# Two-layer block: softmax's transposed probabilities put on the diagonal by DMA instead of by copies, and the values' products moved ahead of both up units

### What does this kernel compute?

```python
def _L0_ffn_ref(hidden_states, ...):                 # x: (32 batches, 32 tokens, 256)
    x = _rmsnorm(hidden_states, ln1_w)
    # _attention: 16 heads of 16, causal, within a batch of 32 tokens
    scores = einsum('bqhd,bkhd->bhqk', q, k) / sqrt(16)
    probs = softmax(where(causal, scores, min))
    out = einsum('bhqk,bkhd->bqhd', probs, v)
    attn = out @ Wo.T
    mod = 0.1 * tanh(attn @ A)
    h = _rmsnorm(residual, ln2_w)
    gate = silu(h @ W_in_base.T + mod * (h @ A) @ B)
    up = h @ W_up_base.T
    return residual + (gate * up) @ W_down.T

x = x + L0_ffn(L0_cond(x))        # L0_cond: a 32x32 weight per batch, gathered
x = x + L1_ffn(L1_cond(x))        # L1_ffn: a mixture of 16 experts, top 4, and a shared expert
```

### Which lines change?

Each of the four squares-by-heads strips of `exT` (32 partitions, 512 values) is moved to its place on the diagonal by a DMA of the sync engine's queue, and no longer by VectorE and ScalarE. `exd` becomes batch-major: [128, 2, 4 batches, 512], so that each partition's part is one contiguous row, and the products read 64 values from each of the four batches; the evictions of the result follow that order of columns. TensorE's products of tile u-2 stand directly behind the scores of tile u+1, ahead of the first up unit. Of the eight DMAs that fill DRAM, four are asked for before the first tile, and the other four one by one behind the strips of tiles 0 to 3.

```diff
-        exd = sb("exd", [P, 2, HEADS, P])
+        exd = sb("exd", [P, 2, 4, 512])
...
-        def on_diagonal(copy, done, u, b4s):
-            for b4 in b4s:
-                ins = copy(exd[SEQ * b4:SEQ * b4 + SEQ, u % 2, :, SEQ * b4:SEQ * b4 + SEQ],
-                           exT[SEQ * b4:SEQ * b4 + SEQ, u % 2, :].rearrange("p (h q) -> p h q", q=SEQ))
-            ins.then_inc(done, 1)
...                                        # the sync engine
+            def diagonal(u):
+                sp.wait_ge(exT_ready, u + 1)
+                if u >= 2:
+                    sp.wait_ge(pv_ready, u - 1)
+                for b4 in range(4):
+                    at = slice(SEQ * b4, SEQ * b4 + SEQ)
+                    sp.dma_start(exd[at, u % 2, b4, :], exT[at, u % 2, :]).then_inc(exd_moved[u % 2], 16)
...
-            for s in range(0, SLOT_TILES, 8):
-                n = min(8, SLOT_TILES - s)
+            def fill_slots(g):
+                s, n = 8 * g, min(8, SLOT_TILES - 8 * g)
                 sp.dma_start(slots_d[s * P:(s + n) * P, :].rearrange("(s p) c -> p s c", p=P),
                              spread(fill[:], 1, n)).then_inc(filled, 16)
-            for a in range(2):
-                sp.dma_start(sum_d[a].rearrange("(s p) d -> p s d", p=P),
-                             spread(fill[:, 0:D], 1, TILES + 1)).then_inc(sum_zeroed, 16)
+            for g in range(4):
+                fill_slots(g)
+            for u in range(TILES):
+                diagonal(u)
+                if u < 2:
+                    sp.dma_start(sum_d[u].rearrange("(s p) d -> p s d", p=P),
+                                 spread(fill[:, 0:D], 1, TILES + 1)).then_inc(sum_zeroed, 16)
+                elif u < 4:
+                    fill_slots(u + 2)
...                                        # ScalarE: its diagonal(u) and the calls are gone
             def even_heads(u):
                 act_e.wait_ge(pv_ready, u + 1)
-                o = bank[4 + u % 2][:, :].rearrange("p (c e q) -> p c e q", c=KC, e=2)
-                A(attnT[:, :, P * u:P * u + P], o[:, :, 0, :], ACT.Copy, ...)
+                o = bank[4 + u % 2][:, :].rearrange("p (c b e q) -> p c b e q", c=KC, e=2, q=SEQ)
+                A(attn_of(u), o[:, :, :, 0, :], ACT.Copy, ...)
...                                        # VectorE: its diagonal(u) and the calls are gone
             def turn(u):
                 dve.wait_ge(normed, u + 1)
                 if u >= 2:
-                    dve.wait_ge(exd_act, u - 1)
+                    dve.wait_ge(exd_moved[u % 2], 64 * (u // 2))
                 V.transpose(exT[:, u % 2, :], ex[:, u % 3, :]).then_inc(exT_ready, 1)
...                                        # TensorE
             def pv(u):
-                pe.wait_ge(exd_act, u + 1)
-                pe.wait_ge(exd_dve, u + 1)
+                pe.wait_ge(exd_moved[u % 2], 64 * (u // 2 + 1))
                 pe.wait_ge(v_kept, 4) if u < 2 else pe.wait_ge(attn_ready, u - 1)
                 for c in range(KC):
                     for j in range(4):
                         ins = MM(bank[4 + u % 2][SEQ * j:SEQ * j + SEQ, 256 * c:256 * c + 256],
                                  v_sb[:, u, P * c + SEQ * j:P * c + SEQ * j + SEQ],
-                                 exd[:, u % 2, 8 * c + 2 * j:8 * c + 2 * j + 2, :].rearrange("p e q -> p (e q)"),
+                                 exd[:, u % 2, :, 256 * c + 64 * j:256 * c + 64 * j + 64],
                                  start=True, stop=True)
                 ins.then_inc(pv_ready, 1)
             for u in range(TILES):
                 if 2 <= u + 1 < TILES:
                     scores(u + 1)
-                up_unit(2 * u)
                 if u >= 2:
                     pv(u - 2)
+                up_unit(2 * u)
                 up_unit(2 * u + 1)
```

More of the change, by code:

```diff
@@ L308, in program @@
         kx_act, kx_dve = sem("kx_act"), sem("kx_dve")
-        scored, shifted, exped, summed, normed, exT_ready, exd_act, exd_dve, pv_ready, attn_even, attn_ready = map(
-            sem, ("scored", "shifted", "exped", "summed", "normed", "exT_ready", "exd_act", "exd_dve", "pv_ready",
+        scored, shifted, exped, summed, normed, exT_ready, pv_ready, attn_even, attn_ready = map(
+            sem, ("scored", "shifted", "exped", "summed", "normed", "exT_ready", "pv_ready",
                   "attn_even", "attn_ready"))
+        exd_moved = [sem(f"exd_moved{r}") for r in range(2)]
         woa_mm, woa_ready, up_mm, up_ready, ha_mm, mod_mm, mod_act, m_ready, m_lo = map(
@@ L352, in half, with attn_of @@
             return slice(HALF * h, HALF * h + HALF)
+        def attn_of(u):
+            return attnT[:, :, P * u:P * u + P].rearrange("p c (b q) -> p c b q", q=SEQ)
         def mask_k(op, done, g, c, heads):
@@ L660, in exp @@
                 A(ex[:, u % 3, :], ex[:, u % 3, :], ACT.Exp).then_inc(exped, 1)
[L662 to L668, removed]
             def even_heads(u):
                 act_e.wait_ge(pv_ready, u + 1)
-                o = bank[4 + u % 2][:, :].rearrange("p (c e q) -> p c e q", c=KC, e=2)
-                A(attnT[:, :, P * u:P * u + P], o[:, :, 0, :], ACT.Copy, scale=K["pair_of"][:, 0:1]).then_inc(attn_even, 1)
+                o = bank[4 + u % 2][:, :].rearrange("p (c b e q) -> p c b e q", c=KC, e=2, q=SEQ)
+                A(attn_of(u), o[:, :, :, 0, :], ACT.Copy, scale=K["pair_of"][:, 0:1]).then_inc(attn_even, 1)
             keep_qv(0)
@@ L704, in _ @@
                 keep_up(2 * u)
-                if u:
-                    diagonal(u - 1)
                 keep_up(2 * u + 1)
@@ L722, in _ @@
                     down_high(u - 4)
-            diagonal(TILES - 1)
             even_heads(TILES - 2)
@@ L1002, in turn @@
                 if u >= 2:
-                    dve.wait_ge(exd_act, u - 1)
+                    dve.wait_ge(exd_moved[u % 2], 64 * (u // 2))
                 V.transpose(exT[:, u % 2, :], ex[:, u % 3, :]).then_inc(exT_ready, 1)
[L1006 to L1012, removed]
             def odd_heads(u):
                 dve.wait_ge(attn_even, u + 1)
-                o = bank[4 + u % 2][:, :].rearrange("p (c e q) -> p c e q", c=KC, e=2)
-                a_ = attnT[:, :, P * u:P * u + P]
-                V.scalar_tensor_tensor(a_, o[:, :, 1, :], K["pair_of"][:, 1:2], a_, ALU.mult, ALU.add).then_inc(attn_ready, 1)
+                o = bank[4 + u % 2][:, :].rearrange("p (c b e q) -> p c b e q", c=KC, e=2, q=SEQ)
+                a_ = attn_of(u)
+                V.scalar_tensor_tensor(a_, o[:, :, :, 1, :], K["pair_of"][:, 1:2], a_, ALU.mult, ALU.add).then_inc(attn_ready, 1)
             V.tensor_tensor(res[:], hn[:], res[:], ALU.add)
```

### What does the profiler show before the change?

The page is one execution under the profiler, slowest core; times in us unless marked ns, Lnnn a source line. Parts: engine busy times, 40 slices in busy tenths (PEclk is TensorE's granted clock), DMA queues, the critical chain, the costliest instruction groups (busy, mean ns, idle before and its releaser), DMA issues.

```text
span 377.3 us, 6867 instructions
## 1 busy us (share of the span) xinstructions
PE 311.3 (83%) x1953; PEld 253.7 (67%) x1954; DVE 240.2 (64%) x646; ACT 195.3 (52%) x431; POOL 162.2 (43%) x125
## 2 busy tenths in 40 slices
PE   0779899898959999899799990599999999999800
PEld 0368665546439898797588890488788888888600
DVE  2379588888375565716998972476566666666405
ACT  1566777798464444347376833245455555555400
POOL 7500014155200242000177878926566666666630
PEclk9989989999999999999999996589999999999955
DMA  5398992002198000300134365227677777777476
GB/s 150 95 360 270 323 333 76 0 2 80 43 330 329 0 3 0 78 0 2 33 130 140 138 204 203 67 61 112 115 109 123 122 114 124 117 119 118 56 142 233
DMA packets 44079, 47.68 MB, mean 126 GB/s; under 512 B 4938, under 2 KB 42378, under 8 KB 44058
## 3 DMA queue, kind: packets, MB, share of 16 engines
q1 hardware_dynamic: 35497, 36.40, 30.7%
q0 software_dynamic: 8560, 11.02, 18.6%
HBM read 26.19 MB, written 21.22 MB: 126 GB/s over the span
## 4 chain that ended last, share of the span: by engine, by line
PE 48%; DVE 12%; DMA 12%; issue 11%; POOL 9%; ACT 6%; SPq 1%; POOLq 0%; DVEq 0%; ACTq 0%
PE bank L1312 34%; POOL slots_d L563 8%; DMA sum_d<-y,dest 7%; PE bank L1638 4%; PE bank L1606 3%; PE bank L1629 2%; DVE g_sb L1070 2%; DMA sums_in<-sum_d 1%; DVE dn_l L1257 1%; PE bank L1415 1%; DMA wgath<-in_cond_w,cond_rows 1%; ACT exd L668 1%; DVE kx L977 1%; POOL wgath L505 1%; PE bank L1366 1%
## 5 line engine op out<-in xcount | busy, mean ns | idle before, releaser
L584 POOL DMA_INDIRECT sum_d<-y,dest x47 | 73.4, 1562 | 44.7 <-DMA sum_d<-y,dest 18.8
L563 POOL DMA_INDIRECT slots_d<-rows,slot x32 | 36.3, 1133 | 12.8 <-issue 9.4
L1312 PE MATMUL bank<-e_gu_h,e_in_h 128*128 x94 | 35.7, 380 | 1.0 <-DVE e_in_l L1230 0.8
L853 ACT ACTIVATE y<-bank,wd 128x256 f32<-128x256 f32 x47 | 22.3, 475 | 23.7 <-PE bank L1638 23.7
L514 POOL TENSOR_TENSOR ex<-ex,rtotal 128x512 f32<-128x512 f32 x8 | 8.4, 1051 | 57.7 <-DVE rtotal L998 57.7
L1606 PE MATMUL bank<-consts,slot_rows 128*128 128x128 f32 x94 | 19.3, 289 | 15.7 <-DMA slot_rows<-slots_d 12.8
L1312 PE MATMUL bank<-e_gu_h,e_in_l 128*128 x94 | 31.3, 333 | 0.0
L1312 PE MATMUL bank<-e_gu_l,e_in_h 128*128 x94 | 31.2, 332 | 0.0
L846 ACT ACTIVATE sil<-bank 128x176 f32<-128x176 f32 x47 | 14.9, 317 | 29.2 <-PE bank L1312 29.2
L1606 PEld LDWEIGHTS bank<-consts,slot_rows 128*128 128x128 f32 x94 | 12.6, 146 | 23.6 <-DMA slot_rows<-slots_d 15.7
L1638 PE MATMUL bank<-e_dn,actT 88*128 x94 | 28.0, 379 | 0.0
(11 more groups left out here) (270 smaller groups left out, 1005.6 us busy)
## 6 DMA issues: line engine op xcount, KB each, us to landing
slot_rows<-slots_d SPq DMA_DIRECT2D x47, 144.0 KB, 2.6
slots_d<-fill SPq DMA_DIRECT2D x5, 1152.0 KB, 12.4
e_gu<-in_e_gu SPq DMA_DIRECT2D x8, 704.0 KB, 9.7
sum_d<-fill SPq DMA_DIRECT2D x2, 1152.0 KB, 13.1
e_dn<-in_e_dn SPq DMA_DIRECT2D x3, 704.0 KB
sums_in<-sum_d SPq DMA_DIRECT2D x8, 256.0 KB, 5.4
sgu<-in_s_gu SPq DMA_DIRECT2D x10, 128.0 KB, 2.4
res<-in_x SPq DMA_DIRECT2D x2, 512.0 KB, 4.3
```

The lines of the kernel that those rows point to most:

```text
L563: pool.indirect_dma_start(slots_d, bass.IndirectOffsetOnAxis(slot[:, i * TOPK + k:i * TOPK + k + 1], 0), rows[:, i, :], None, bounds_check ...
L584: pool.indirect_dma_start(sum_d[s % 2], bass.IndirectOffsetOnAxis(dest[:, r:r + 1], 0), y[:, r, :], None, bounds_check=TOK + P - 1, comput ...
L853: A(y[:, r, :], bank[6 + q][:, 0:D], ACT.Copy, scale=wd[:, r, 0:1]).then_inc(r_y, 1)
L1312: ins = MM(out, a_, b_, start=start and j == 0, stop=stop and j == len(parts) - 1, **kw)
```

### What were the times without the change?

| | us |
|---|---|
| time, median of 3 runs | 377.35 (376.93 to 378.07) |
| the profiled execution's own time | 379.05 |
| its span | 377.3 |
| TensorE busy over the span | 311.3 |
| one copy to the diagonal, VectorE (x16), median | 0.417 |
| one copy to the diagonal, ScalarE (x16), median | 0.627 |
| TensorE, VectorE, ScalarE, GpSimd busy from 48 to 108 us | 54.04, 47.40, 43.66, 19.78 |

### Did it help?

Slower: a run takes 1.3% more time than it did.

The changed kernel takes 381.31 us (median of 10; 379.28 to 384.99) against 376.32 us for the kernel before (median of 10; 374.03 to 378.07). The ratio is 1.0132, with a 95% interval of 1.0094 to 1.0171: slower by 1.3%. The forecast was 375.8 us, faster, with a range of 374.2 to 377.9; it had started from 377.35 us, the median of three.

What follows compares the result with a forecast made beforehand. TensorE was taken to bound the stage from about 52 to 97 us. Waits removed 3.4 plus alternation 1.2 minus added waits 3.1 gave 1.5 us saved, from 377.35 to 375.8 us, range 374.2 to 377.9.

Steps and rivals of the forecast that it cites:

- TensorE sets the pace: From about 52 to 97 us TensorE bounds the kernel, an undisturbed round starting every 5.40 us with no idle time.
- the copies' weight on VectorE and ScalarE: Block copies, two per tile on each engine, delay both from tile 3 on; removing them saves TensorE 3.4 us of waits.
- From transpose to blocks landed: Per tile, four DMA issues and the landing take 2.7 us from the transpose's end until the blocks are in place.
- Three waits: TensorE waits for DMA-moved blocks: 0.9 us at the first tile, 1.2 and 1.0 us later, 3.1 us added.
- the one with key masks: The tile whose round has key masks ahead of its transpose: TensorE waits 1.2 us for its blocks.
- the last round: TensorE's last round in the stage, which has no scores: it waits 1.0 us for the blocks.
- A wait costs its length: TensorE's added waits for blocks were counted at their own lengths, 3.1 us in all, with no term for the clock.
- Fewer alternations: Two up units side by side on TensorE save about 0.2 us per round, 1.2 us over six.
- The strongest way to the other side: A fill between two tiles holds the queue; early tiles land 1 us later, four waits give 378.6 us; slower 0.15.

### Why was the prediction wrong?

The kernel became slower by 1.3% because each tile's softmax blocks now reach TensorE about 4 us after their transpose, and the new order asks for them one up unit (1.4 us) earlier. TensorE waited 9.0 us for them, and behind two of those waits, 3.8 and 2.4 us, its granted clock fell to the lower level, which cost 3.2 us more. Neither half does it alone: with the DMAs but the old order the kernel took 376.94 us, with the new order but the copies 377.09, and the kernel before 376.87 (31 executions beside these). With both halves, but one DMA per tile in place of four, it took 375.15 us.

Point by point:

- *TensorE sets the pace, and the copies' weight on VectorE and ScalarE costs it 3.4 us of waits that go.* Right. TensorE no longer waits for up's evictions, and both engines have idle time: VectorE waits 22.1 us in the stage for ScalarE's half of the attention's eviction, which itself waits for TensorE. The 0.6 us that the profile left without a name in the kernel before were indeed a wait for the blocks: VectorE's two copies ended 0.1 us ahead of the products at 81.98. They had taken 2.82 us in place of 0.84, beside an operation of GpSimd, a cause that the prediction did not name:

```profile
79.06 2.82 DVE L364 COPY exd<-exT 32x512 f32<-32x512 f32 x2
...
78.78 2.39 POOL L524 TENSOR_TENSOR wg_l<-wg,wg_h 128x1024 fp32r<-128x1024 f32 x1 [2.14 <-ACT wg_h L698]
```

- *From transpose to blocks landed, 2.7 us.* This is the step that failed. The prediction allowed 0.6 us for all four issues; one issue takes 0.59 us (median of 32), and the last DMA's landing counts from behind the other three: 1.93 + 2.07 = 4.0 us, 3.9 to 4.1 at every tile that TensorE waited for. The profile of the kernel before had the price, four issues in 1.91 us:

```profile
90.19 1.91 SPq L418 DMA_DIRECT2D sgu<-in_s_gu  x4
```

A single DMA per tile shows how much hung on this one term: 2.54 us from transpose to products, and 375.15 us. That this is near the 375.8 forecast from 2.7 us is in part luck: the waits were still 4.8 us and not 3.1, and the shorter round made up for 0.9 of the difference. The Trainium skill, in "DMA: Bandwidth & Descriptors", Rules for kernel authors, advises one 128-partition transfer over two transfers to disjoint partition halves; by that rule the four strips of 32 partitions were the wrong cut, and the run with one DMA agrees, with 1.5 us less from the first tile's transpose to its products.
- *Three waits, 3.1 us in all.* It was five, 9.0 us: 3.8, 2.4, 1.1, 1.0 and 0.7. The prediction had found the first tile, the one with key masks and the last round; the 1.3 us that each block came later lengthened the first (forecast 0.9) and the second (1.2) and made waits of 1.1 and 0.7 us at two more tiles; the wait of the last round without scores measured 1.0, as forecast, behind a tile that had already waited. The first was longer by another 1.6 us because that execution came to it early, and gained nothing by it: with the late fills moved behind all blocks TensorE came 1.6 us later, the first wait was 2.2 us, and the time, 380.8 us, was nearly the same.
- *A wait costs its length.* This is a second step that failed: the prediction took every wait at its own length, and the clock stands nowhere in it. The two long waits were followed by matmuls spaced by 0.43 us in place of 0.23, 3.2 us in all, about half as much as the added waits (5.6). The Trainium skill describes such a chain in "TensorE: Matmul & The Clock Gate", HAM oscillation: a wait for a DMA is followed by work at the lower clock. This trace agrees, with a granted clock of 0.72 from 58 to 63 us and 0.55 from 73.5 to 77; with waits of at most 2.3 us (one DMA per tile) and 1.2 us (the old order) the rows of the stage show 1.00. The length of the wait does not settle it alone: behind the same idle time of 1.02 us, at 46 to 47 us in both profiles, the kernel before was granted 0.70 from 48 to 53 us and the changed kernel 1.00. So 3.2 us is what this profile lost behind the two waits; the profile with the late fills behind all blocks lost 1.4 us, behind one wait.
- *Fewer alternations save 0.2 us per round.* The mechanism was right and the size low: a round went from 5.40 to 5.05 us, 2.1 us over six and not 1.2. It belongs to the order and not to the new layout: with the order put back the round was 5.41 us. It is what lets the new order with the copies come out even in spite of 5.6 us of waits for them.
- *The strongest way to the other side: a DMA that fills DRAM holds the queue between two tiles, 378.6 us.* The side was right and the cause was not. (Its price does not follow from its own terms either: four waits of 1 us on top of 375.8 give 379.8.) With all late fills behind the blocks' DMAs the kernel still took 380.8 us, and the first tile's blocks, ahead of any late fill, were as late as ever (4.05 us). The mechanism is real all the same: behind a fill the blocks of the second and fourth tiles landed 5.9 and 5.1 us after their transpose, but in the changed kernel no product was waiting for them.

What stays open: whether the old order with DMAs, or the new order with copies, differs at all from the kernel before, since both intervals include 1; how much of the 5.0 us between the medians is clock, since each kernel has one profile; and one DMA that puts the strips on the diagonal by itself was not tried.

### What carries over to other kernels?

Price a hand-over by DMA as the issues in front of the last one plus one landing, here 0.6 us each plus 2.1, and compare it with the work that TensorE has between the producer's end and its own need. Moving the consumer forward and lengthening the hand-over each cost nothing here while that slack lasted; with both changes the slack was spent twice. Where a long wait is left, add what the matmuls behind it may lose at the lower clock.

### What was not expected of the hardware?

- An issue on the sync engine's queue took 0.59 us (median of 32; at least 0.51, at most 1.44) for 32 partitions of 2 KB; a load over 128 partitions (`aT`, 128 KB) took 0.38 us, and the one DMA per tile of 256 KB 0.47 (median of 8). A quarter of the rows did not make a cheaper issue.
- Landing hardly depended on size: 2.0 us (median) for 64 KB from SBUF to SBUF, 2.3 for 256 KB. With a fill in flight on the same queue it took up to 4.8 us for 64 KB.
- A VectorE copy of 32 partitions by 512 values took 2.4 us in place of 0.42 while GpSimd subtracted 128x1024 values (2.39 us), in the kernel before and again with the copies put back.
- The clock's part was more than half of the added waits in the changed kernel's profile (3.2 of 5.6 us), and it came and went between nearly equal waits: it fell after an idle time of 2.4 us in the changed kernel (0.55 over the next 3.5 us) and stayed at 1.00 after one of 2.3 us in the run with one DMA per tile.
